# A graph-attention layer on eight cores: the last row group's inverse root moves from GpSimd to ScalarE and VectorE

### What does this kernel compute?

```python
q = x @ Wq.T + bq                       # 4096 x 512
k = key @ Wk.T + bk
v = value @ Wv.T + bv
scores = (q @ k.T) / 4096 ** 0.5 * adj
scores = where(abs(scores) < 1e-05, -1e9, scores)
h = x + (softmax(scores) @ v) @ Wm.T + bm
out = (h - mean(h)) / sqrt(var(h) + 1e-05)   # over the 512 columns of a row
```

### Which lines change?

For row group 3 alone, ScalarE takes the square root of the variance, VectorE its reciprocal and then the shift -mean * rs, and ScalarE normalises the second half from the bank with that scale and shift, as it does for whole groups. VectorE's own subtraction for the second half is gone, and GpSimd's loop ends with group 2. A spare square root, whose result is not used, stands on ScalarE ahead of the first group's normalisation.

```diff
--- before.py
+++ after.py
@@ -105,6 +105,7 @@
         rsum, rinv = sb("rsum", [G]), sb("rinv", [G])
         stats, mean_var = sb("stats", [G, STAT_WIDTH]), sb("mean_var", [G, 2])
         minus_half, rs, shift = (sb(n, [G]) for n in ("minus_half", "rs", "shift"))
+        std, spare_std = sb("std", [1]), sb("spare_std", [1])
 
 
         raw = [sb(f"raw{k}", [PIECES, W]) for k in range(SLOTS)]
@@ -184,7 +185,8 @@
         projected, y_done, stats_done = sem("projected"), sem("y_done"), sem("stats_done")
         var_ready, half_set, eps_set = sem("var_ready"), sem("half_set"), sem("eps_set")
         root_done, shift_ready = sem("root_done"), sem("shift_ready")
-        centred, scaled, last_scaled, normed = sem("centred"), sem("scaled"), sem("last_scaled"), sem("normed")
+        last_std, last_root, last_shift = sem("last_std"), sem("last_root"), sem("last_shift")
+        scaled, last_scaled, normed = sem("scaled"), sem("last_scaled"), sem("normed")
 
         block = ctx.enter_context(nc.Block())
 
@@ -554,14 +556,19 @@
                 g, c, to = OUT_PARTS[k]
                 act.activation(bank[:, to, c], y[:, g, c], ACT.Copy, scale=rsum[:, g:g + 1]).then_inc(out_seeded, 1)
 
+            act.activation(spare_std[:], rsum[:, 0:1], ACT.Sqrt)
+
             for g in range(G - 1):
                 act.wait_ge(shift_ready, g + 1)
                 act.activation(y[:, g], y[:, g], ACT.Identity, bias=shift[:, g:g + 1],
                                scale=rs[:, g:g + 1]).then_inc(normed, 1)
-            act.wait_ge(centred, 1)
-            act.wait_ge(root_done, G)
-            act.activation(y[:, G - 1, HALVES[1]], y[:, G - 1, HALVES[1]], ACT.Copy,
-                           scale=rs[:, G - 1:G]).then_inc(last_scaled, 1)
+            act.wait_ge(var_ready, G)
+            act.activation(std[:], mean_var[:, G - 1, 1:2], ACT.Sqrt).then_inc(last_std, 1)
+            _, _, src_1 = OUT_PARTS[-1]
+            act.wait_ge(last_root, 1)
+            act.wait_ge(last_shift, 1)
+            act.activation(y[:, G - 1, HALVES[1]], bank[:, src_1, HALVES[1]], ACT.Identity,
+                           bias=shift[:, G - 1:G], scale=rs[:, G - 1:G]).then_inc(last_scaled, 1)
 
         @block.gpsimd
         def _(pool):
@@ -576,14 +583,13 @@
             pool.wait_ge(summed, len(VALUE_UNITS) - 1)
             pool.partition_all_reduce(row_sum, sums[:, 0], P, ADD_PARTITIONS).then_inc(row_sums, 1)
             pool.wait_ge(half_set, 1)
-            for g in range(G):
+            for g in range(G - 1):
                 one = slice(g, g + 1)
                 pool.wait_ge(var_ready, g + 1)
                 pool.tensor_tensor(rs[:, one], mean_var[:, g, 1:2], minus_half[:, one], ALU.pow).then_inc(root_done, 1)
-                if g < G - 1:
-                    pool.wait_ge(root_done, g + 1)
-                    pool.tensor_scalar(shift[:, one], mean_var[:, g, 0:1], rs[:, one], -1.0, ALU.mult,
-                                       ALU.mult).then_inc(shift_ready, 1)
+                pool.wait_ge(root_done, g + 1)
+                pool.tensor_scalar(shift[:, one], mean_var[:, g, 0:1], rs[:, one], -1.0, ALU.mult,
+                                   ALU.mult).then_inc(shift_ready, 1)
 
         @block.vector
         def _(dve):
@@ -869,13 +875,15 @@
             statistics(G - 1)
             statistics(G)
             moments(G - 1, G + 1)
-            dve.wait_ge(var_ready, G)
-            (_, _, src_0), (_, _, src_1) = OUT_PARTS[SEEDED_PART:]
-            dve.tensor_scalar(y[:, G - 1, HALVES[1]], bank[:, src_1, HALVES[1]], mean_var[:, G - 1, 0:1], None,
-                              ALU.subtract).then_inc(centred, 1)
-            dve.wait_ge(root_done, G)
+            dve.wait_ge(last_std, 1)
+            last = slice(G - 1, G)
+            dve.reciprocal(rs[:, last], std[:]).then_inc(last_root, 1)
+            dve.wait_ge(last_root, 1)
+            dve.tensor_scalar(shift[:, last], mean_var[:, G - 1, 0:1], rs[:, last], -1.0, ALU.mult,
+                              ALU.mult).then_inc(last_shift, 1)
+            (_, _, src_0) = OUT_PARTS[SEEDED_PART]
             dve.tensor_scalar(y[:, G - 1, HALVES[0]], bank[:, src_0, HALVES[0]], mean_var[:, G - 1, 0:1],
-                              rs[:, G - 1:G], ALU.subtract, ALU.mult).then_inc(scaled, 1)
+                              rs[:, last], ALU.subtract, ALU.mult).then_inc(scaled, 1)
 
 
 def kernel(x, adj, L0_gnn_key, L0_gnn_value, L0_gnn_Wq, L0_gnn_bq, L0_gnn_Wk, L0_gnn_bk,
```

### What does the profiler show before the change?

The page is one execution under the profiler, slowest core; times in us unless marked ns, Lnnn a source line. Parts: engine busy times, 40 slices in busy tenths (PEclk is TensorE's granted clock), DMA queues, the critical chain, the costliest instruction groups (busy, mean ns, idle before and its releaser), DMA issues.

```text
span 229.0 us, 2557 instructions; the slowest of 8 cores (227.8 to 229.0 us)
## 1 busy us (share of the span) xinstructions
PE 222.6 (97%) x994; PEld 184.4 (80%) x994; DVE 193.5 (85%) x214; ACT 118.7 (52%) x135; POOL 20.4 (9%) x16
## 2 busy tenths in 40 slices
PE   8799999999999999999999999999999999999992
PEld 7588888888888888888888888888888888888881
DVE  3589989797099999998899999999999999843763
ACT  2359696553156765763324865655555566310422
POOL 0002300000000000000003006600000000005022
PEclk9999999999999999999999999999999999999999
DMA  7899974006999685773501943414150000000013
GB/s 175 269 327 342 325 248 163 0 3 173 279 312 323 215 284 175 258 218 152 183 0 25 277 138 112 139 44 122 66 183 0 0 3 0 0 0 0 3 46 137
DMA packets 10285, 32.74 MB, mean 143 GB/s; under 512 B 801, under 2 KB 929, under 8 KB 8226
## 3 DMA queue, kind: packets, MB, share of 16 engines
q1 hardware_dynamic: 10274, 32.58, 44.6%
HBM read 31.53 MB, written 1.05 MB: 142 GB/s over the span
## 4 chain that ended last, share of the span: by engine, by line
PE 93%; DMA 3%; DVE 1%; issue 1%; ACT 0%; POOL 0%; SPq 0%; POOLq 0%; ACTq 0%
PE bank L268 29%; PE bank L267 29%; PE bank L269 29%; DMA xw_s<-xw_in 3%; PE bank L284 1%; PE bank L292 1%; PE bank L288 1%; PE bank L402 0%; PE bank L399 0%; PE bank L406 0%; SPq L232 0%; DVE y L845 0%; DVE stats L853 0%; POOLq L90 0%; POOL rs L582 0%
## 5 line engine op out<-in xcount | busy, mean ns | idle before, releaser
L267 PE MATMUL bank<-qp_h,hi 128*128 128x512 f32 x128 | 49.8, 389 | 0.0
L268 PE MATMUL bank<-qp_l,hi 128*128 128x512 f32 x128 | 49.8, 389 | 0.0
L269 PE MATMUL bank<-qp_h,lo 128*128 128x512 f32 x128 | 49.8, 389 | 0.0
L267 PE MATMUL bank<-p_h,hi 128*128 128x512 f32 x124 | 48.2, 389 | 0.0
L268 PE MATMUL bank<-p_l,hi 128*128 128x512 f32 x124 | 48.2, 389 | 0.0
L269 PE MATMUL bank<-p_h,lo 128*128 128x512 f32 x124 | 48.2, 389 | 0.0
L595 DVE TENSOR_TENSOR lo<-raw,hi 128x1024 fp32r<-128x1024 f32 x34 | 41.9, 1240 | 0.1
L443 ACT ACTIVATE hi<-raw 128x1024 fp32r<-128x1024 f32 x34 | 35.4, 1046 | 6.1 <-DMA raw<-keyT_in 6.1
L508 ACT ACTIVATE mag<-t_s 128x1024 f32<-128x1024 f32 (+1 forms) x17 | 17.2, 1012 | 33.3 <-DVE t_s L700 33.3
L524 ACT ACTIVATE p_h<-t_s 128x1024 fp32r<-128x1024 f32 (+1 forms) x17 | 17.2, 1010 | 32.7 <-PE bank L269 32.6
L700 DVE TENSOR_TENSOR t_s<-bank,adj_s 128x1024 f32<-128x1024 f32 (+1 forms) x17 | 19.6, 1156 | 10.9 <-DMA adj_s<-adj_in 7.4
(11 more groups left out here) (101 smaller groups left out, 249.6 us busy)
## 6 DMA issues: line engine op xcount, KB each, us to landing
raw<-keyT_in SPq DMA_DIRECT2D x8, 1024.0 KB, 10.7
adj_s<-adj_in SPq DMA_DIRECT2D x8, 1024.0 KB, 8.8
raw<-value_in SPq DMA_DIRECT2D x8, 1024.0 KB, 6.4
xw_s<-xw_in SPq DMA_DIRECT2D x2, 512.0 KB, 8.9
wk_s<-Wk_in SPq DMA_DIRECT2D x4, 256.0 KB, 9.4
raw<-WmT_in SPq DMA_DIRECT2D x1, 1024.0 KB, 16.9
raw<-Wv_in SPq DMA_DIRECT2D x1, 1024.0 KB, 8.7
y<-x_in SPq DMA_DIRECT2D x1, 1024.0 KB, 7.0
```

The lines of the kernel that those rows point to most:

```text
L267: pe.matmul(dst, ah, bh, start=start, stop=False, skip_group_check=True)
L268: pe.matmul(dst, ah, bl, start=False, stop=False, skip_group_check=True)
L269: return pe.matmul(dst, al, bh, start=False, stop=stop, skip_group_check=True)
```

### What were the times without the change?

| what | value |
|---|---|
| time, median of 3 runs (lowest to highest) | 230.56 us (230.36 to 230.94) |
| span of the profiled execution, slowest core | 229.0 us |
| spans of all eight cores | 227.8 to 229.0 us |
| TensorE matmul busy | 222.6 us (97%) |
| VectorE busy | 193.5 us (85%) |
| ScalarE busy | 118.7 us (52%) |
| GpSimd busy | 20.4 us (9%) |
| last matmul starts | 224.29 us |
| store of the last group issued | 226.60 us |

### Did it help?

The edit hardly moved the run time (+0.37%).

The changed kernel takes 231.51 us, median of 7 runs (230.97 to 232.03), against 230.55 us before (230.36 to 230.94, 7 runs): ratio 1.0037, 95% interval 1.0026 to 1.0049. It is 0.96 us slower. The forecast was 230.5 us, no difference. The profiled execution has a span of 229.6 us on its slowest core, core 2.

The account below looks back on a forecast made before the run. TensorE bounds the kernel almost everywhere; behind the last matmul, 0.15 + 0.21 + 0.36 = 0.72 us replaces 0.67 to 0.73 us, moving the end -0.1 to +0.1 us: forecast 230.5 us, range 230.0 to 231.0 us.

Parts of the forecast that it names:

- The end then moves by -0.1 to +0.1 us: Behind the last matmul: scalings starting 0.72 us after the variance, against 0.67 to 0.73 before, shift the end by that little.
- The chain: Between last variance and last scalings: root 0.21 us, reciprocal and shift 0.36 together, handovers 0.15, replacing GpSimd's power and its handovers.
- three handovers of 0.05 us: Between the small steps from last variance to last scalings: three engine-to-engine waits of about 0.05 us, 0.15 us in all.
- a little towards shorter: At the program's end: within -0.1 to +0.1 us, leaning shorter because both small VectorE steps were taken at their upper bound.
- The table: On ScalarE before the first shift: the square root's table load, 1.28 us, is hidden in a 4.34 us wait.
- The rival named: In ScalarE's tail: a scaling brings the old table back, so the root's reloads, giving about 231.8 us; chance of slower 0.08.

### Why was the prediction wrong?

**The main cause.** The change makes ScalarE's stream three instructions longer (186 to 189 recorded, waits included), and that moves an instruction fetch, a DMA packet of 8192 bytes that brings an engine more of its instructions, from behind the program's end to 0.3 to 0.6 us behind the issue of the last store. On one DMA engine the fetch goes ahead of that engine's share of the store, eight of 128 packets. From the store's issue to the end it was 2.40 to 2.46 us on every core and is 2.38 to 3.49 us now, the longer the fetch lasts; the slowest core sets the time. Of the 0.96 us that the kernel lost, the longer arithmetic is 0.11 us; the other 0.85 us lies within the up to 1.07 us (3.49 - 2.42) by which this stretch grew. With three idle copies on ScalarE and nothing else changed, the kernel before took 231.61 and 231.25 us, against 230.48 us unchanged in the same series. With three implied waits, two recorded instructions, taken out of the changed kernel, the same stretch was 2.39 to 2.49 us again.

**The step that failed** is the one from the start of the last two scalings, 0.72 us behind the variance against 0.67 to 0.73 us, to "The end then moves by -0.1 to +0.1 us". It took all that follows the last scaling, the store's 2.4 us, as fixed; the runs showed up to 3.49 us there. The profile of the kernel before gave a hint: three instruction packets on queue 14 and a store that ends the program with 2 us and more of landing, where a fetch could fall.

**The chain** was nearly right, and at the edge of its bounds. The power's 0.55 us on GpSimd gave way to a root of 0.20 us (estimated 0.21), a reciprocal of 0.17 us (bounded by 0.18) and a shift of 0.21 us (bounded by 0.18, too low: a reciprocal's row didn't bound another operation). ScalarE's scaling from the bank with a shift took 0.56 us where the one in place took 0.51 us. The forecast also counted three handovers of 0.05 us where there are four: variance to root 0.03 us, root to reciprocal 0.03 us, reciprocal to shift 0.04 us, shift to ScalarE's scaling 0.10 us, where a wait of its own stands in between. So that scaling began 0.78 us behind the variance, 0.05 us later than before (0.73 us), and took 0.06 us longer: from the start of the last aggregate, which makes the variance, to the last store's issue it is 1.64 us against 1.53 us, so 0.11 us slower where "a little towards shorter" was forecast.

**The table** was right: one more load, 1.28 us, inside a wait that still had 2.83 us left. **The rival named**, a second load in the tail for about 231.8 us, did not happen: a first load at the start and one at 214.40 us are all. That the time, 231.51 us, came near that figure is chance: the reason is another.

**What stays open**: why the same fetch lasted 0.34 us on one core and 1.48 us on another; and the whole time of the changed kernel with the fetch moved away, with every core granted 0.99 or more, which no run gave. The stretches and the core spans say about 0.1 to 0.2 us above the kernel before.

### What carries over to other kernels?

This kernel ends when its last store has landed, so whatever else the DMA engines do in that moment counts. When a small edit changes the time by more than its own rows, compare the stretch from the last store's issue to the end on every core, and look in the DMA view of that stretch for a packet of an instruction queue; if one is there, a few instructions more or fewer on the engine whose stream it feeds can move it away: two recorded instructions fewer or eight more did here. Judge an edit of the tail only with that fetch away from the store in both kernels, or it is judged by its count of instructions.

### What did the runs show that was not expected?

A fetch on queue 14 carries 8192 bytes and lasted 0.31 to 1.74 us in the tails of these profiles. It is fired ahead of the instructions themselves: with eight more spare roots it started when only 179 or 180 of ScalarE's recorded instructions had started, where in the changed kernel 188 had.

The Trainium skill, page "Runtime: NRT & Kernel Launch", section "Instruction fetch mechanics", says that an engine's sequencer fetches the next block of instructions by a DMA queue of its own while it runs the current one, in blocks of 16 KiB, and that a crossing is mostly hidden. The trace agrees for queue 8, eight packets with 0.13 MB, 16 KiB each. The packets on queue 14 are half that, and beside the changed kernel's last store one cost up to 1.07 us (3.49 - 2.42); there the measurement decides.

The Trainium skill, page "DMA: Bandwidth & Descriptors", section "Queues, rings and completion order", says that a DMA engine takes turns among its queues by whole packets. The trace agrees as far as it goes: on core 2 of the changed kernel eight packets of the last store started only when the fetch on queue 14 had ended (227.98 us).
